# Four residual layers on eight cores: when ACT normalises x and copies probabilities, and when weights are rounded

### What is the reference?

```python
# x is 128 x 64 x 256; each layer adds its result to x
x = x + L0(x)   # 16-head attention, one shared key/value head, learned bias, causal, key mask, one null key
x = x + L1(x)   # the same with q and k of unit norm ("cosine"), bias from a small network of positions
x = x + L2(x)   # mixture of 8 experts (top 2) and a shared expert
x = x + L3(x)   # as L0, other weights

# attention (L0, L3):
xn = layernorm(x, g_in)
q = xn @ Wq; k, v = split(xn @ Wkv)            # 16 heads of 64; one k, v head
sim = q @ k.T + bias                           # null column first, causal and key masks
out = softmax(sim) @ v @ Wo
return layernorm(out, g_out)
# L1: q = l2norm(q) * q_scale; k = l2norm(k) * k_scale; sim = q @ k.T * 8 + bias
#     bias = silu(ln(silu(ln(pos @ w0 + b0)) @ w1 + b1)) @ w2 + b2, by i - j
# L2: y = sum over top 2 of (leaky(x @ w_gate[e]) * (x @ w_up[e])) @ w_down[e], plus the shared expert
```

### What was edited?

ACT normalises the tile of an odd step (where the step has one tile) in the next step, after the scaling of y. In even steps of L1 the probabilities are copied and the second part of the items taken ahead of the first exponential, and the third part ahead of the second one; in all other steps the copies of the probabilities stand between the two exponentials. VectorE computes the statistics of y and x before the roots of the query norms. Three entries of the position network are scheduled one step or one part later. The gate weights are loaded before the position bias is stored, and rounded in steps 6 and 7 in place of 8 to 11; up weights are loaded ahead of the down weights, and rounded in steps 13 and 14. GpSimd computes the remainders of down and up weights in two pieces a step, in place of one. ACT does its roundings ahead of the exponentials.

```diff
 def even_step(m):
-    return [[], [("q", m, 1, 0)], [("q", m, 2, 0), ("q", m, 3, 1)]]
+    return [[("q", m, 1, 0)], [], [("q", m, 2, 0), ("q", m, 3, 1)]]
...
-    for at, entry in ((1, ("pos", 0, 0, 0)), (2, ("pos", 1, 0, 0)), (4, ("pos", 2, 0, 0)), (5, ("pos", 3, 0, 0))):
-        plan[at][2].append(entry)
+    for at, n in ((2, 0), (3, 1), (5, 3)):
+        plan[at][2].append(("pos", n, 0, 0))
+    plan[5][1].insert(0, ("pos", 2, 0, 0))
...
 # DMA issues
+            sp.wait_ge(prep_ready, 2)
+            for k in range(KC):
+                sp.dma_start(w_gate[:, k], ...).then_inc(w_gate_landed, 16)
             bank, count = freed("pos", 3)
             sp.wait_ge(item_free[bank], count)
             sp.dma_start(rel_dram, rel_sb).then_inc(rel_stored, 16)
...
-            sp.wait_ge(prep_ready, 2)
-            for k in range(KC):
-                sp.dma_start(w_gate[:, k], ...).then_inc(w_gate_landed, 16)
-            sp.wait_ge(y_done, NT)
-            sp.dma_start(w_down, a["L2_cond_w_down"].rearrange("e m n -> m e n")).then_inc(w_down_landed, 16)
             sp.wait_ge(gate_split, KC)
             for k in range(KC):
                 sp.dma_start(w_up[:, k], ...).then_inc(w_up_landed, 16)
-            sp.wait_ge(up_split, KC)
+            sp.wait_ge(y_done, NT)
+            sp.dma_start(w_down, a["L2_cond_w_down"].rearrange("e m n -> m e n")).then_inc(w_down_landed, 16)
+            sp.wait_ge(up_split, 2 * KC)
             load_q_weights("L3")
...
# ACT, step(s)
                 items(s, 0)
                 if due(s - 3, s):
                     scale_y(s - 3)
-                exponential(s, 0)
-                items(s, 1)
-                late = s % 2 and not cosine(s)
-                if not late:
+                if s % 2 == 0 and s and alone(s - 1):
+                    normalised_x(x_tile_at(s - 1)[0], s - 1)
+                if s == 2:
+                    for k in range(KC):
+                        prepare("L1", "kv", k)
+                if s in (3, 4):
+                    prepare("L1", "q", s - 3)
+                if s in (6, 7):
+                    round_gate(s - 6)
+                if s in (11, 12):
+                    round_down(s - 11)
+                if s in (13, 14):
+                    round_up(s - 13)
+                if s in (1, 4):
+                    pos_exponential(s // 4)
+                if s % 2 == 0 and cosine(s):
+                    items(s, 1)
+                    if due(s - 1, s):
+                        take_probs(s - 1)
+                    exponential(s, 0)
+                    items(s, 2)
                     exponential(s, 1)
-                if due(s - 1, s):
-                    take_probs(s - 1)
-                if late:
+                else:
+                    exponential(s, 0)
+                    items(s, 1)
+                    if due(s - 1, s):
+                        take_probs(s - 1)
                     exponential(s, 1)
-                if s in (1, 3):
-                    pos_exponential(s // 2)
-                items(s, 2)
-                for tile in x_tile_at(s):
-                    normalised_x(tile, s)
+                    items(s, 2)
+                if s % 2 == 0 or not alone(s):
+                    for tile in x_tile_at(s):
+                        normalised_x(tile, s)
                 if s == 1:
                     for half in range(2):
                         round_out("L0", half)
-                if s == 1:
-                    for k in range(KC):
-                        prepare("L1", "kv", k)
-                if s in (2, 3):
-                    prepare("L1", "q", s - 2)
-                if s in (8, 9):
-                    round_gate(s - 8)
-                if s in (11, 12):
-                    round_down(s - 11)
                 if s == MOE_TILES - 2:
                     for i in range(KC):
                         front(0, i)
-                    round_up(0)
                 if s == MOE_TILES - 1:
                     front(0, KC)
-                    round_up(1)
...
# GpSimd: remainders in two pieces a step, the first ahead of normalise
+            def weights_low(s, n):
+                if s in (12, 13):
+                    down_low(2 * (s - 12) + n)
+                if s in (14, 15):
+                    up_low(2 * (s - 14) + n)
...
                     finish_y(s - 3)
+                weights_low(s, 0)
                 for k in range(2):
                     normalise(s, k)
...
-                if s in (0, 2):
-                    pos_norm(s // 2)
+                if s in (0, 3):
+                    pos_norm(s // 3)
...
-                if s in (12, 13):
-                    ... round_low(s - 12, ...)   # a half of w_down at once
-                if s in (14, 15):
-                    round_low(s - 14, ...)       # a half of w_up at once
+                weights_low(s, 1)
...
# VectorE, step(s)
                 items(s, 1)
-                if s in (1, 3):
-                    pos_norm(s // 2)
+                if s in (1, 4):
+                    pos_norm(s // 4)
                 for k in range(2):
                     sums(s, k)
-                for kind, m, n, bank in ITEMS[s]:
-                    if (kind, n) == ("qs", 1):
-                        query_norms(m)
                 if due(s - 2, s):
                     y_stats(s - 2)
                 if x_tile_at(s):
                     x_stats(x_tile_at(s), s)
-                if s in (1, 3):
-                    pos_silu(s // 2)
+                for kind, m, n, bank in ITEMS[s]:
+                    if (kind, n) == ("qs", 1):
+                        query_norms(m)
+                if s in (1, 4):
+                    pos_silu(s // 4)
                 items(s, 2)
...
-                if s in (2, 3, 4):
-                    prepare("L1", ("kv", "q", "q")[s - 2], (0, 0, 1)[s - 2])
                 if s == 2:
-                    prepare("L1", "kv", 1)
+                    for k in range(KC):
+                        prepare("L1", "kv", k)
+                if s in (3, 4):
+                    prepare("L1", "q", s - 3)
...
-                if s in (10, 11):
-                    gate_low(s - 10)
+                if s in (6, 7):
+                    gate_low(s - 6)
```

More of the change, by code:

```diff
@@ L594, in _ @@
             sp.dma_start(s_down, a["L2_cond_sw_down"].rearrange("(c p) n -> p c n", p=P)).then_inc(w_shared_landed, 16)
+            sp.wait_ge(prep_ready, 2)
+            for k in range(KC):
+                sp.dma_start(w_gate[:, k], a["L2_cond_w_gate"][:, k * P:(k + 1) * P, :].rearrange("e p m -> p e m")
+                             ).then_inc(w_gate_landed, 16)
             bank, count = freed("pos", 3)
@@ L606, in _ @@
             load_rest("L1")
-            sp.wait_ge(prep_ready, 2)
-            for k in range(KC):
-                sp.dma_start(w_gate[:, k], a["L2_cond_w_gate"][:, k * P:(k + 1) * P, :].rearrange("e p m -> p e m")
-                             ).then_inc(w_gate_landed, 16)
-            sp.wait_ge(y_done, NT)
-            sp.dma_start(w_down, a["L2_cond_w_down"].rearrange("e m n -> m e n")).then_inc(w_down_landed, 16)
             sp.wait_ge(gate_split, KC)
@@ L922, in gate_up @@
                     elif chunk < 2:
-                        pe.wait_ge(up_split, KC)
+                        pe.wait_ge(up_split, 2 * KC)
                         pe.wait_ge(prT_ready, 2 * (MOE_TILES - 1) + c + 1)
@@ L946, in down @@
                 if chunk == 0:
-                    pe.wait_ge(down_split, 2)
+                    pe.wait_ge(down_split, 4)
                     wait_taken(MOE_TILES - 1)
@@ L1203, in front @@
                     if g and i == 0:
-                        sa.wait_ge(up_split, KC)
+                        sa.wait_ge(up_split, 2 * KC)
                     nc.scalar.activation(xT_parts[g % 2][0][:, i, :], front_bank(g, i), ACT.Copy).then_inc(front_high, 1)
@@ L1477, in keys, with down_low, up_low @@
                    w["nk"].unsqueeze(1).unsqueeze(1).to_broadcast([P, 2, 2, DH]), ALU.subtract).then_inc(kd_ready, 1)
-            def round_low(n, parts, whole, rounded, done):
-                pool.wait_ge(rounded, n + 1)
-                tt(parts[1], whole, parts[0].bitcast(F32), ALU.subtract).then_inc(done, 1)
+            def down_low(n):
+                part = slice(n * E // 4, (n + 1) * E // 4)
+                pool.wait_ge(down_rounded, n // 2 + 1)
+                tt(down_parts[1][:, part], w_down[:, part], down_parts[0][:, part].bitcast(F32), ALU.subtract).then_inc(down_split, 1)
+            def up_low(n):
+                k, part = n // 2, slice(n % 2 * E // 2, (n % 2 + 1) * E // 2)
+                pool.wait_ge(up_rounded, k + 1)
+                tt(up_parts[1][:, k, part], w_up[:, k, part], up_parts[0][:, k, part].bitcast(F32), ALU.subtract).then_inc(up_split, 1)
+            def weights_low(s, n):
[3 more added lines that the diff above has]
+                    up_low(2 * (s - 14) + n)
             def out_low(name, half):
@@ L1514, in step @@
```

(6 more changed lines are left out.)

### What did one profiled run look like?

One profiled execution on the slowest core, in us unless ns is written; L12 is line 12 of the kernel. 1 busy time (PEld: TensorE's weight loads), 2 busy tenths in 40 slices (PEclk: granted clock), 3 DMA queues, 4 the chain that ended last, 5 costly groups with the idle time before them and its releaser, 6 DMA issues.

```text
span 466.0 us, 10008 instructions; the slowest of 8 cores (458.9 to 466.0 us)
## 1 busy us (share of the span) xinstructions
PE 387.2 (83%) x3930; PEld 322.5 (69%) x3930; DVE 286.3 (61%) x629; ACT 215.4 (46%) x379; POOL 204.3 (44%) x289
## 2 busy tenths in 40 slices
PE   5778695988959759888698899999999787988773
PEld 5767584967739548676576577878789686877562
DVE  1465678667666683695977446747454435576772
ACT  3446456354654553646354425233534444555442
POOL 6673744455645533739676120003200333355752
PEclk9889899799997997999799999999999978999998
DMA  7774200002700200030002060000000000000000
GB/s 156 91 155 134 72 2 0 1 1 48 193 1 2 84 9 1 1 86 6 2 1 90 2 159 3 0 1 0 1 0 2 2 1 1 1 13 13 25 24 23
DMA packets 24966, 16.44 MB, mean 35 GB/s; under 512 B 11072, under 2 KB 24152, under 8 KB 24920
## 3 DMA queue, kind: packets, MB, share of 16 engines
q1 hardware_dynamic: 24920, 15.81, 14.2%
HBM read 14.75 MB, written 1.06 MB: 34 GB/s over the span
## 4 chain that ended last, share of the span: by engine, by line
PE 43%; issue 19%; DVE 14%; ACT 10%; POOL 10%; DMA 2%; SPq 1%; POOLq 0%; DVEq 0%; ACTq 0%
PE y_ps L856 8%; PE pj_ps L706 6%; PE y_ps L847 5%; PE sc_ps L927 4%; PE pt_ps L927 4%; PE pt_ps L706 3%; POOL ex L1444 3%; ACT oT_high L1138 2%; PE pv_ps L828 2%; DVE sc L1782 2%; DMA wo_landing<-in_L_cond_wg 2%; DVE den L1789 2%; POOL xy_rstd L1418 2%; PE pv_ps L958 2%; ACT prT L1156 2%
## 5 line engine op out<-in xcount | busy, mean ns | idle before, releaser
L1444 POOL TENSOR_TENSOR ex<-sc,mx 128x520 f32<-128x520 f32 x48 | 50.7, 1057 | 108.8 <-DVE mx L1784 106.5
L1452 POOL TENSOR_TENSOR pr<-ex,rc 128x512 f32<-128x512 f32 x48 | 50.2, 1046 | 39.8 <-DVE rc L1792 39.7
L1148 ACT ACTIVATE ex<-ex 128x520 f32<-128x520 f32 x48 | 30.5, 635 | 64.4 <-POOL ex L1444 64.4
L1789 DVE TENSOR_REDUCE den<-ex 128x8 f32<-128x520 f32 x48 | 33.3, 693 | 43.0 <-ACT ex L1148 42.8
L847 PE MATMUL y_ps<-wo_landing,oT_plain 128*128 128x256 f32 x128 | 35.5, 440 | 10.4 <-ACT oT_plain L1138 7.3
L847 PEld LDWEIGHTS y_ps<-wo_landing,oT_plain 128*128 128x128 f32 x128 | 27.8, 223 | 17.7 <-issue 8.4
L856 PE MATMUL y_ps<-wo_high,oT_high 128*128 128x256 f32 x120 | 20.7, 321 | 18.1 <-ACT oT_high L1138 15.1
L1784 DVE TENSOR_REDUCE mx<-sc 128x8 f32<-128x520 f32 x48 | 33.4, 695 | 1.6
L828 PE MATMUL pv_ps<-prT,vD 64*64 64x512 f32 x192 | 27.0, 634 | 7.5 <-ACT prT L1156 4.2
L856 PEld LDWEIGHTS y_ps<-wo_high,oT_high 128*128 128x128 f32 x120 | 17.4, 216 | 22.5 <-ACT oT_high L1138 18.5
L1156 ACT ACTIVATE prT<-pt_ps 128x512 f32<-128x512 f32 x48 | 26.0, 591 | 9.4 <-PE pt_ps L806 9.3
(11 more groups left out here) (374 smaller groups left out, 1158.1 us busy)
## 6 DMA issues: line engine op xcount, KB each, us to landing
wq_landing<-in_L_cond_Wq SPq DMA_DIRECT2D x3, 1024.0 KB, 6.8
X<-in_x SPq DMA_DIRECT2D x4, 256.0 KB, 6.2
wo_first<-in_L_cond_Wo SPq DMA_DIRECT2D x1, 1024.0 KB, 8.4
wo_landing<-in_L_cond_Wout SPq DMA_DIRECT2D x1, 1024.0 KB, 8.3
wq_landing<-in_L_cond_w_gate SPq DMA_DIRECT2D x2, 512.0 KB, 10.3
w_down_landing<-in_L_cond_w_down SPq DMA_DIRECT2D x1, 1024.0 KB, 5.8
wq_landing<-in_L_cond_w_up SPq DMA_DIRECT2D x2, 512.0 KB, 4.9
wo_landing<-in_L_cond_Wo SPq DMA_DIRECT2D x1, 1024.0 KB, 7.4
```

The lines of the kernel that those rows point to most:

```text
L1444: tt(ex[:, k], sc[:, k], mx[:, k].unsqueeze(2).to_broadcast([P, NP, S + 1]), ALU.subtract).then_inc(shifted, 1)
L1452: tt(pr[:, s % 2, :, k, :], ex[:, k, :, 0:S], rc[:, k].unsqueeze(2).to_broadcast([P, NP, S]), ALU.mult).then_inc(pr_ready, 1)
L1789: linked(nc.vector.tensor_reduce(den[:, k], ex[:, k], AX_X, ALU.add))
```

### What were the times without the change?

| | |
|---|---|
| median of 3 runs | 468.09 us (468.04 to 468.17) |
| the profiled execution | 467.7 us, span 466.0 us on core 5 |
| spans of the cores | 458.9 to 466.0 us |
| mean granted TensorE clock, by core | 0.945 to 0.963 |
| busy: TensorE matmul, VectorE, ACT, GpSimd | 387.2, 286.3, 215.4, 204.3 us |
| chain that ended last | PE 43%, issue 19%, DVE 14%, ACT 10%, POOL 10%, DMA 2% |

### What happened to the run time?

The edit cost 1.1% of the run time.

| | before | after |
|---|---|---|
| median | 468.13 us (468.04 to 468.66, 4 runs) | 472.57 us (470.38 to 474.50, 4 runs) |
| ratio | | 1.0106, 95% interval 1.0073 to 1.0139 |
| spans of the cores, profiled execution | 458.9 to 466.0 us | 464.2 to 471.1 us |
| mean granted clock, by core | 0.945 to 0.963 | 0.895 to 0.909 |

The changed kernel is 1.1% slower by the ratio, which, like the ratios further down, leaves out executions in which some cores ran far behind the others at a lower clock. The first rows are of the pages of core 5, before and after the change: the granted clock in 40 slices of the span, in tenths.

What follows compares the result with a forecast made beforehand. In attention steps 1 to 15 TensorE was taken to be bound by a ring through the other engines. Gains of 6, 2, 2 and 1 us make 11, less a quarter for new waits 8.5: 459.5 us, range 451 to 467.

Steps and rivals of the forecast that it cites:

- The step that failed: Experts: the prediction gave them no term; its only clock term was the lower clock of projections after TensorE idles.
- the sum: Attention steps 1 to 15: gains of about 6, 2, 2 and 1 us, 11 in all, 8.5 after new waits.
- ACT's wait for x in odd steps: Ends of odd steps 1 to 9: normalisation leaves ACT's queue, next scores 1.5 us sooner each, about 6 us gained.
- The estimate of 1.5 us for the scores of step 8: After step 7: VectorE's next scores, begun at 140.54 before, come only 1.5 us sooner, though TensorE's projection starts some 4 sooner.
- The clock after an idle stretch: Output projections after odd steps: higher clock in two of five brings perhaps half of 2 x 2.4 us, 2 us.
- Probabilities ahead of the exponential in even cosine steps: Four even cosine steps: softmax ends up to 4 us later each, 16 us, about 475 us; slower has chance 0.14.
- The position network and smaller roundings: Position network a step later: 2 us counted of TensorE's 4.4 us wait; smaller roundings about 1 us.

Runs made afterwards that it cites:

- the second measurement: The changed kernel with nothing altered, profiled and timed again beside the one with filled waits, on the second chip; 455.04 us, ratio 0.9774.
- the four altered kernels: Change with odd-step x normalised in place 477.84 us, or first exponential first 468.37; kernel before with x a step later 471.24, or waits filled 465.68.

### Why was the prediction wrong?

The prediction said 459.5 us and faster; measured were 472.57 us, against 468.13 before. The main cause of that outcome is TensorE's granted clock: in the profiled execution it stood at 0.81 over most or all of the experts on all eight cores, and over the four executions 13 of 16 pairs of cores had a mean clock below 0.93. On the slowest core the experts took 142.1 us in place of 125.9, a loss of 16.2 us against a gain of some 11 us elsewhere, 2.4 of which were already there when step 0 began on that core. The same kernel, timed again on a chip where no pair fell to that level, took 455.04 us, 0.9774 times the time before (0.9755 to 0.9793), with its experts in 125.0 us.

- **The step that failed** is one that the sum did not have. The prediction left the experts' time as it was before, at a granted clock of 1.00, and looked at the clock only where TensorE idles; a third level, 0.81 of full speed besides 1.2 and 2.4 GHz, was put at nothing. The rows of one execution at full clock held no sign of it. What the runs showed in its place is a loss of about 13 us over the experts on six cores and 16 on two. The Trainium skill, page "TensorE: Matmul & The Clock Gate", section "Seeing it yourself", describes a peak-current limiter that takes a whole die to 13/16 of the clock, 81.2%, once three of its cores run dense matmuls, and holds it while the load lasts. The level agrees with the 0.81 here; the whole die does not (in one execution cores 0 and 1 had it alone, with a loss of 15 us beside their neighbours), and neither does the end, which came 158 to 161 us after the onset in each of the nine stretches traced.
- **That 455.04 us lies in the predicted range of 451 to 467 is in part luck.** The sum took its whole gain from steps 1 to 15. By the medians of cores at full clock the change took 2.0 us off steps 0 to 7 and 2.2 off steps 8 to 14, where the sum had 8.5, and 4.3 off the steps from 16 on and 0.9 off the experts, which it had put at nothing. Which part of the change brings the 4.3 was not tried by itself; with x of odd steps back in place these last steps still took 98.2 us, not the 102.1 of before. The sum itself has two slips: five steps at 1.5 us are 7.5 us, not 6, and 11 less a quarter is 8.25, not 8.5.
- **ACT's wait for x in odd steps, 6 us in the sum**, was mis-sized. The kernel before with only that normalisation a step later and the statistics ahead of the query roots took 448.7 us on cores at full clock against 461.5, 12.8 us less; by the stages of its trace 10.1 us lay in steps 0 to 14 and 2.8 in the steps from 16 on. The change with that normalisation back in place gained only 1.7 us there. How much of it is the normalisation and how much the statistics was not separated. The estimate of 1.5 us for the scores of step 8 can't be judged: they began 3.0 us earlier (137.51 in the second measurement, 140.54 before), but that core was 3.4 us earlier at step 0 already.
- **The clock after an idle stretch, 2 us in the sum**, looks set too low as well. Extra products in three waits of the kernel before, in steps 4, 8 and 10, with no other change, brought 6.7 us on cores at full clock, more than the 2.4 us a projection that the prediction reckoned with. In the profiled execution 2.2 us of it came in steps 0 to 7, 3.1 in steps 8 to 14, and nothing behind them.
- **Probabilities ahead of the exponential in even cosine steps**, the way to a slower kernel that the prediction named, is real, a quarter of the 16 us that it could have cost, and yet the largest loss at full clock: steps 8 to 14 took 99.3 us with the new order and 95.3 with the old one, and about as much, 94.8, with neither it nor the smaller parts of the change. The longest wait of TensorE for x is 4.46 us with the new order and 1.87 with the old. TensorE did run ahead, as the prediction expected, and in step 8 the first exponential was not delayed; the second was, by 0.9 us, and with it the normalised x.
- **The position network and smaller roundings, 3 us in the sum**, show no net gain: the product that waited 4.4 us waits 2.0 us, but x a step later and the statistics first reach by themselves, at 12.8 us, what they reach with all other parts but the new order of ACT, 12.9. By stages the other parts are not idle but cancel: steps 0 to 7 took 1.5 us more with them (107.8 against 106.3), steps 8 to 14 took 0.5 more, the experts 0.6 less and the steps from 16 on 0.9 less. They were not tried one by one.
- **What stays open** is what brings on the 0.81. It came to the kernel before too (5 of 28 pairs on one chip, 3 of 28 on another), to the change on 13 of 16 pairs at one time and on none of 16 at another, and no undone part and no filled wait kept it away. That the change, or parts of it, make it more frequent is neither shown nor excluded: on the first chip of the experiments 19 of 20 executions of the four altered kernels had a low pair, against 4 of 7 of the kernel before, and on the second one of eight against two of seven. What is shown is the price by place: with only attention under it, 999 products against 1005 got done in 94 us, and the core fell 2.5 us behind by step 8; under the experts, 741 against 955 in 140 us, and 15.8 us. In the kernel before, cores of pairs with a mean clock near 0.90 lost 3.7 us on one chip (465.2 against 461.5) and 14 on the other (476.5 against 462.7), and two pairs at 0.79 to 0.83 lost 24 to 29; where in the execution their low clock lay was not traced.

### What carries over to other kernels?

A kernel whose longest stage keeps TensorE full depends on the clock that the chip grants at that time: look at the clock of each core, compare cores at equal clock first, and time the two kernels on more than one chip before a difference of 1% is believed. Work that waits on a chain through three engines is best taken out of the queue of the engine that feeds TensorE; here moving one activation, and a block of small roots on VectorE behind the statistics, brought 12.8 us, and with all other parts added the gain was smaller, 11.0 us on another chip. Compare by stages too: a time near the forecast can hide a gain that came from elsewhere. Where TensorE idles long enough to lose its clock, the wait costs more than its length, so that even discarded products can pay: in three waits they brought 6.7 of 461.5 us.

### What did the runs show of the hardware?

- Besides 1.2 and 2.4 GHz there is a third level, 0.81 of full speed. In all nine stretches that the traces hold it came to both cores of a pair (0 and 1, 2 and 3, 4 and 5, 6 and 7) within 0.3 us of each other, by their own time, and in some executions not to the whole die: cores 0 and 1 alone had it beside six others at a mean clock of 0.955 to 0.969.
- In these nine it began 4 to 6 us after the clock of both cores had returned from 1.2 to 2.4 GHz, and lasted 158 to 161 us, over attention with TensorE busy for 93% of the time (87.55 of 94 us) and over the experts with 98% (136.57 of 140 us). Most such returns brought nothing: the changed kernel timed again had 9 to 11 of them on each core and never the 0.81. That a return is the cause is not shown.
- Its price is the work of TensorE that has no slack: on one pair of cores compared within one execution 15.8 us over the experts, and 6.1 us over attention up to step 15.
- It may come twice in an execution: one pair had it from 58 to 218 and from 235 to 395 us, with a mean clock of 0.843 and spans of 471.9 us. Another, of which there is no trace, had a mean clock of 0.80 and spans of 477 us.
